# Eight graphs a core, last layer norm: ScalarE roots and VectorE reciprocals in place of GpSimd's powers for graphs 4 to 7, and a later start of GpSimd's gamma sums

**Profiler page.** How to read it: one execution, slowest core, us unless ns; L and a number is a source line. 1 busy time by engine, 2 the same in 40 slices (tenths; PEclk the granted TensorE clock), 3 DMA queues, 4 the chain that set the end, 5 groups by cost and what they waited for, 6 DMA issues and landing times. The chain is left out here.

```text
span 272.0 us, 6105 instructions; the slowest of 8 cores (270.2 to 272.0 us)
## 1 busy us (share of the span) xinstructions
PE 258.5 (95%) x2068; PEld 227.3 (84%) x2068; DVE 182.1 (67%) x612; ACT 158.6 (58%) x480; POOL 152.0 (56%) x182
## 2 busy tenths in 40 slices
PE   3999999999999999999999999999999999999990
PEld 2788778899888799888899888788999988899980
DVE  2548867999997967736775754679665664326674
ACT  3447878898989667484856875698200267630000
POOL 1005645778667785768779779639922436003331
PEclk9999999999999999999999999999999999999998
DMA  6999463003403310600003102413854012000011
GB/s 159 315 130 279 91 162 134 2 1 120 144 8 115 117 60 29 180 25 4 2 9 140 31 1 87 105 45 106 167 119 133 15 44 61 0 0 2 30 50 37
DMA packets 25231, 22.17 MB, mean 81 GB/s; under 512 B 9968, under 2 KB 24432, under 8 KB 25200
## 3 DMA queue, kind: packets, MB, share of 16 engines
q1 hardware_dynamic: 25200, 21.77, 29.8%
HBM read 17.84 MB, written 3.93 MB: 80 GB/s over the span
## 5 line engine op out<-in xcount | busy, mean ns | idle before, releaser
L755 ACT ACTIVATE probs<-scores,neg_max 128x128 f32<-128x128 f32 x160 | 62.2, 395 | 10.9 <-DVE neg_max L951 9.4
L643 PE MATMUL bank<-xT,w_slot 128*128 128x512 f32 x216 | 51.2, 393 | 0.0
L1199 POOL TENSOR_TENSOR probs<-probs,weight 128x512 f32<-128x512 f32 x40 | 40.7, 1042 | 17.0 <-DVE weight L972 14.5
L643 PEld LDWEIGHTS bank<-xT,w_slot 128*128 128x128 f32 x216 | 40.1, 188 | 8.6 <-issue 0.4
L951 DVE CUSTOM_DVE_ANT_0 scores<-bank,adj 128x128 f32<-128x128 f32 x160 | 35.1, 286 | 0.4 <-PE bank L557 0.3
L755 ACT ACTIVATION_READ_ACCUMULATOR probs<-scores,neg_max 128x1 f32 x160 | 30.8, 193 | 0.0
L767 ACT ACTIVATE pT<-bank 128x512 f32<-128x512 f32 x40 | 21.1, 591 | 11.7 <-PE bank L581 11.7
L515 PE MATMUL bank<-xT,w_slot 128*128 128x512 f32 x108 | 27.0, 397 | 0.0
L1020 DVE TENSOR_TENSOR gT<-bank,gT 128x512 fp32r<-128x512 f32 x24 | 16.2, 686 | 15.2 <-ACT gT L809 15.0
L1247 POOL TENSOR_TENSOR z_scalars<-z_scalars,minus_half 128x1 f32<-128x1 f32 x8 | 6.4, 800 | 34.0 <-DVE z_scalars L1035 34.0
L515 PEld LDWEIGHTS bank<-xT,w_slot 128*128 128x128 f32 x108 | 19.7, 188 | 4.0
(11 more groups left out here) (134 smaller groups left out, 519.6 us busy)
## 6 DMA issues: line engine op xcount, KB each, us to landing
stage<-in_L_gnn_w_dram SPq DMA_DIRECT2D x8, 576.0 KB, 4.9
x_nat<-in_x_dram SPq DMA_DIRECT2D x2, 768.0 KB, 16.9
x<-x_nat SPq DMA_DIRECT2D x8, 192.0 KB, 3.5
v<-x SPq DMA_DIRECT2D x8, 192.0 KB, 2.8
out_dram<-xb SPq DMA_DIRECT2D x7, 192.0 KB, 1.9
probs<-in_x_turned_dram SPq DMA_DIRECT2D x3, 256.0 KB, 5.5
pT<-in_x_turned_dram SPq DMA_DIRECT2D x1, 768.0 KB, 15.3
stage<-in_L_gnn_Wk_dram SPq DMA_DIRECT2D x3, 192.0 KB, 5.5
```

The source lines that it names most:

```text
L643: mm = pe.matmul(f_banks[F_AT[k]], w[:, a, c, (m % PIECE) * P:(m % PIECE + 1) * P], xT[:, b, c, :], start=i == 0, stop=i == len(todo) - 1)
L755: op = act.activation(probs[:, n % 2, h, :], scores[:, h, :], ACT.Exp, scale=-1.0, bias=neg_max[:, n % 2, h:h + 1], accum_out=row_sum[:, n ...
L1199: pool.tensor_tensor(probs[:, n % 2, hs, :], probs[:, n % 2, hs, :], weight[:, n % 2, hs].unsqueeze(2).to_broadcast([P, HB, P]), ALU.mult) ...
```

**Old kernel.**

| what | before |
|---|---|
| time of the profiled execution | 273.83 us |
| its span, slowest core | 272.0 us (cores: 270.2 to 272.0) |
| TensorE busy | 258.5 us (95%) |
| VectorE, ScalarE, GpSimd busy | 182.1, 158.6, 152.0 us |
| end of the last matmul, from the span's start | 264.7 us |
| low half of a 128x1152 weight piece on VectorE (L896), mean of 10 | 1.50 us |
| addition of epsilon to the variance (L1051), mean of 8 | 0.154 us |

**Computes.**

```python
def _layernorm(x, axis=-1, eps=1e-05):
    m = jnp.mean(x, axis=axis, keepdims=True)
    v = jnp.var(x, axis=axis, keepdims=True)
    return (x - m) / jnp.sqrt(v + eps)

def _rmsnorm(x, alpha, gamma):                       # EPS = 1e-06
    x = x * jax.lax.rsqrt(jnp.mean(x * x, axis=-1, keepdims=True) + EPS)
    return alpha * x + gamma
...
x = _rmsnorm(x + attn_out, alpha1, gamma1)
ff = jax.nn.silu(x @ w1 + b1) @ w2 + b2              # 384 -> 1536 -> 384
x = _rmsnorm(x + ff, alpha2, gamma2)
...
x = _layernorm(x + _L1_gnn_ref(...))                 # x here is the layer's input
```

**Patch.** For graphs 4 to 7 ScalarE takes the square root of the mean square (which has its epsilon in it already) and of the variance plus epsilon, epsilon being given as the bias; VectorE takes the reciprocal of each root. VectorE's separate addition of epsilon and GpSimd's two powers are not issued for these graphs. GpSimd's additions of gamma now start after the low half of `w24` is made. One small constant, `ln_eps`, is set at the start.

```diff
+        ln_eps = sb("ln_eps", [P, 1])
...
+            def root(n):
+
+                mine = z_scalars[:, n % 2, :]
+                act.wait_ge(rms_ready, n + 1)
+                act.activation(mine[:, 0:1], mine[:, 1:2], ACT.Sqrt).then_inc(rms_rooted, 1)
+                act.wait_ge(z_moments, n + 1)
+                act.activation(mine[:, 0:1], z_mean_var[:, n % 2, 1:2], ACT.Sqrt, bias=ln_eps[:, :]).then_inc(std_rooted, 1)
...
+            act.wait_ge(half_made, 2)
+            for n in range(G, N):
+                root(n)
...
+            dve.memset(ln_eps[:, :], LN_EPS).then_inc(half_made, 1)
...
             def second_sum(n):
 
+                if n >= G:
+                    dve.wait_ge(rms_rooted, n - G + 1)
+                    dve.reciprocal(z_scalars[:, n % 2, 2:3], z_scalars[:, n % 2, 0:1]).then_inc(inv_rms_ready, 1)
                 dve.wait_ge(inv_rms_ready, n + 1)
...
-                dve.wait_ge(z_moments, n + 1)
-                dve.tensor_scalar(z_scalars[:, n % 2, 3:4], z_mean_var[:, n % 2, 1:2], LN_EPS, None, ALU.add).then_inc(std_ready, 1)
+                if n < G:
+                    dve.wait_ge(z_moments, n + 1)
+                    dve.tensor_scalar(z_scalars[:, n % 2, 3:4], z_mean_var[:, n % 2, 1:2], LN_EPS, None, ALU.add).then_inc(std_ready, 1)
+                else:
+                    dve.wait_ge(std_rooted, n - G + 1)
+                    dve.reciprocal(z_scalars[:, n % 2, 4:5], z_scalars[:, n % 2, 0:1]).then_inc(inv_std_ready, 1)
...
             add_b2(0)
+            pool.wait_ge(w2_low, W2_LATE.index("w24") + 1)
             for n in range(G):
                 add_gamma(n)
             for n in range(N):
                 if n >= G:
                     add_gamma(n)
-                invert(n)
+                else:
+                    invert(n)
```

More of the change, by code:

```diff
@@ L310, in build @@
         std_ready = sem("std_ready")
+        rms_rooted = sem("rms_rooted")
+        std_rooted = sem("std_rooted")
         out_ready = sem("out_ready")
```

**After the run.** Run time stayed within half a per cent, down by 0.34%.

The changed kernel took 273.17 us (median of 22 runs), the kernel before 274.09 us in the same comparison (22 runs). The ratio is 0.9966, with a 95% interval of 0.9954 to 0.9979: faster by 0.92 us of 274.09, by the interval 0.58 to 1.26 us. (Runs in which one die was disturbed are left out of the ratio.)

The account below looks back on a forecast made before the run. TensorE was taken to set the pace from about 190 to 264.7 us, with the last graph's chain behind it. Savings of 0.30 + 0.20 + 0.33, about 0.85 us, made 274.39 into 273.5 us, range 272.9 to 274.3.

Parts of the forecast that it names:

- TensorE's gap: TensorE's wait for the low half of w24, made beside GpSimd's four gamma sums; its 0.30 us were to go.
- The low half: Low half of weight piece w24, 2.05 us beside the gamma sums; expected some 0.5 us sooner once the sums wait.
- The absorbed delay: GpSimd's first power about 1 us late behind the delayed sums; absorbed by VectorE's 1.3 us idle before the next graph's residual.
- The first root: Last graph's chain: root fits under scaling by alpha, reciprocal and hop replace 0.44 us of idle; about 0.2 us saved.
- The second root: Last graph's chain: root, reciprocal and three hops, about 0.53 us, replace addition, idle and hop of 0.86 us; 0.33 us saved.
- The table load: ScalarE's 1.28 us load before its first root, in graph 4; reaches neither the last matmul nor the last graph.
- the three terms: The forecast's summed savings: TensorE's gap 0.30 us, last chain's first root 0.20 us and second root 0.33 us.

**Why the prediction was right, and where its sizes were off.**

**The outcome and its cause.** The kernel got faster by 0.92 us (0.58 to 1.26; 274.09 to 273.17), where 0.85 us less and 273.5 us, from 274.39, were forecast. Two independent gains make it. TensorE's wait in the middle of the feed-forward block is gone, because GpSimd's sums no longer hold up VectorE, which makes the low half of a weight piece there: with the later start of the gamma sums alone, the stretch from the first matmul with the second weight to the last graph's residual fell from 75.26 to 74.71 us. And the last graph's chain behind TensorE is shorter: with the roots alone it fell from 7.35 to 6.72 us. The kernel with the later sums alone took 0.68 us less than the one before (0.14 to 1.20), the kernel with the roots alone 0.41 us less (0 to 0.82), and each left the other distance as it was.

**TensorE's gap: mechanism right, size too small.** The prediction took the 0.30 us of idle time in the row behind the low half of the weight piece as the gain. All of that bracket went, but the wait was worth 0.54 us. Idle time in a row counts from the modelled end of the matmuls before, and groups that follow one another without a wait overlap by that model: in graph 1 of the kernel before, the six matmuls of one group started 1.04 us before the next group. At the gap it was 1.50 us (194.62 - 193.12), so 0.46 us were lost there. The group behind the gap then took 1.64 us to the next one, where 1.56 us is usual without a wait: another 0.08 us. In the changed kernel both distances are without loss on six of eight cores. On the slowest profiled core, whose low half began 0.15 us late, 0.10 us of the loss stayed with no bracket to show it. Start-to-start distances give the price of such a wait, and the bracket came out too low by 0.24 us.

**The low half: a size too small.** It was forecast to be ready 0.5 us sooner. It took 1.36 us instead of 2.05, so 0.69 us less. The 1.50 us that the prediction took for an undisturbed piece was a mean over ten pieces of 1.33 to 2.17 us, of another operation too; six of the ten took 1.33 to 1.36 us.

**The absorbed delay: right.** GpSimd's first power was to come about 1 us late, behind the delayed sums, and the delay was to vanish in 1.3 us of VectorE's idle time. In the changed kernel it starts 2.24 us after graph 0's residual instead of 1.27 us, and graph 0 takes VectorE 5.90 us instead of 4.87 us from the residual to the end of the normalising pass. The idle time before graph 1's residual shrank from 1.32 to 0.28 us, and TensorE kept its pace. Of the room 0.28 us was left. What a longer delay would have cost, no run shows. Part of the longer time is a second collision: the scaling by alpha ran beside the last of the sums and took 1.36 us instead of 0.55.

**The first root: right, size too small.** A root and a reciprocal in place of GpSimd's power were to save 0.20 us behind the scaling by alpha; 0.31 us were measured. The root is hidden under the scaling by alpha, as forecast, and only the reciprocal is left in the chain; it takes 0.16 us and starts 0.09 us before the recorded end of the scaling, where the prediction took 0.20 us and a hop behind that end.

**The second root: right.** Replacing the addition of epsilon and the second power was to save 0.33 us; 0.29 us were measured. The root, which has its bias in a column in memory, took 0.29 us by its row, not 0.21; the reciprocal took 0.17 us.

**The table load: right, with more room than forecast.** The load of 1.28 us was to fall on graph 4 and to reach neither the last matmul nor the last graph. It left VectorE idle for 1.14 us in graph 4 and cost the end nothing. The prediction counted on 0.7 us of idle time before graph 5 and on TensorE not waiting; it did not count that the normalising pass of graph 4, freed of the gamma sum beside it, would fall from 1.17 to 0.48 us, so that 0.80 us of idle time were left even so. With the roots for the last graph alone the load stood in the last chain: 7.92 us instead of 6.72, and the kernel was at 0.9999 of the time before (0.9979 to 1.0019). That is the whole gain, lost by where the first root stands. ScalarE activation tables: per-element evaluation and per-set limits, a page of the Trainium skill, states in its section "What a function is on this engine" that functions of different sets are one table load of 1283 ns apart; the trace's load of 1.28 us agrees.

**The sum.** By the traces the three terms come to 0.54 + 0.31 + 0.29 = 1.14 us, against the 0.30 + 0.20 + 0.33 = 0.83 us of the forecast. The timed 0.92 us lies between, and its interval holds both. That it came within 0.07 us of the forecast 0.85 is in part luck: of the three terms one was low by 0.24 us, one low by 0.11 and one high by 0.04.

**What to carry to other kernels.**

Where a value crosses to a third engine and back in the last chain, look for an engine whose small operation fits under work that the waiting engine does anyway: then only the remaining step counts. If that engine must load a table first, let an earlier, slack item take the load, by a real use of the same function. And where two engines meet in time, look at which one starts first: one short operation of an engine that isn't critical, begun 0.2 us ahead of a critical one, cost 0.70 us here, and one wait on the critical operation took it away.

**What the runs showed of the hardware.**

- **GpSimd and VectorE take turns.** VectorE's low half (both inputs in on-chip memory) took 1.36 us alone and 2.06 us when one GpSimd sum of 1.02 us had begun 0.19 us ahead of it; a sum nearer its end (0.51 us left) cost 0.36 us. Four sums cost no more than one, 2.05 us, and one of the four took 2.12 us itself, where 1.01 is usual. In SBUF — State Buffer, section "SBUF: two separate sides", the Trainium skill calls the pair of ports that the two engines share "an **exclusive lock**, not a bandwidth split": the one that starts first keeps the other out for its whole instruction. By that rule, the trace agrees: the delay is what is left of the sum, less 0.13 to 0.15 us.
- **The same collision, now elsewhere.** Behind the wait the gamma sums run beside graph 0's steps: there the scaling by alpha, two inputs in on-chip memory, took 1.36 us instead of 0.55. In graphs 4 to 6 it went away: the sums no longer stand behind the powers, and the normalising pass took 0.48 us instead of 1.15 to 1.17. Neither touched the end: with the later start of the sums alone, which has the first effect and not the second, the stretch to the last graph's residual is 74.71 us, and with both 74.72.
- **A bias in memory costs.** A one-column root took 0.20 us without and 0.29 us with the epsilon column as bias, in each of the graphs 5 to 7. The two also read different columns. ScalarE: Activation LUTs, section "What ACT_TABLE_LOAD costs", of the Trainium skill has about 93 ns for each such operand, and the trace agrees.
- **GpSimd's power is dear for one column.** 0.80 and 0.55 us by its rows, against 0.20 to 0.29 us for a root and 0.16 us for a reciprocal.
